# Groups of four over four score banks in the last key chunks, and late weights loaded and split before the fifth key stack is ready

## The chip, the cores and the metric

The kernel runs on one core of one Trainium2 chip. The metric is the device time of one execution in microseconds (us). Each engine of the core (TensorE or PE, VectorE or DVE, ScalarE or ACT, GpSimd or POOL, and SyncE or SP, which only issues transfers here) runs its own instruction list in order, and the lists are tied together by semaphores that the kernel sets by hand.

## The reference

One layer of a small perceiver, in float32, for 128 tokens of width 256. Three blocks follow each other, each added to its input:

- Cross attention from the 128 tokens to 2048 context rows (16 heads of 16), with an RMS norm, a mask over the context, an output projection (wo) and a sigmoid gate.
- A differential attention inside each token, across its heads: queries, keys and values from one weight (wqkv), two softmaxes subtracted with a learned factor, an RMS norm, an output projection (wo2) and a bias.
- A mixture of eight experts of width 512 (gate_up, down), the best two weighted per token.

```python
k = (memory_tokens @ wk.T); v = (memory_tokens @ wv.T)
attn = softmax(where(mask, q @ k * scale, -inf)); out = (attn @ v) @ wo.T
x = x + sigmoid(xn @ wg.T) * out
```

## The kernel before

Weights and activations that TensorE multiplies are split into a high part (rounded to the fast matmul type, fp32r) and a low part (the rest), so each product is three fast ones. Splitting a weight w costs a copy (hi) and a subtraction (lo). POOL does most of these: `wo`, `wqkv` and `wo2` on lines 496 to 500, then the experts' `gate_up` on lines 502 to 519. Expert 4 (`POOL_HI`) is shared: ACT makes the high parts of its two halves (line 371) and POOL the low ones (line 506).

Cross attention works over eight pairs of heads. For each pair there is a key stack of 98 rows: high and low keys, copied into place by three transfers from SP's queue (`load_stack`, line 252), and two constant rows written by POOL (`const_rows`, line 464). Stacks 4 to 7 lie where the context was, so they wait for the last value projection (`vproj`). TensorE first computes pieces of scores whose maximum DVE takes (`max_piece` line 639, `reduce_piece` line 985; 32 pieces), DVE joins the maxima, TensorE turns them (`turn_max`), ACT keeps them as a row of the query stack (`keep_max`), and then the pair's eight key chunks are scored in earnest.

The key loop is this second pass. Its unit is a chunk g, 64 in all (`CHUNKS`): `score(g)` is two matmuls into one PSUM bank, ACT takes the exponential into one of six buffers, and `weigh(g)` multiplies it with the values into an accumulator. 13 rounds, written out by hand, run four chunks and two maximum pieces each; they cover chunks 0 to 51 (`TAIL` = 52). Maxima use PSUM banks 0 to 3, scores banks 4 and 5, accumulators banks 6 and 7. The last 12 chunks have no maxima beside them and run in four groups of three over banks 4, 5 and 1. The accumulator of the last pair is in bank 2. When a pair's accumulator is finished, DVE copies it (`acc_s`), `sum_keys` adds its parts on TensorE, DVE divides (`normalise`), `turn_heads` transposes, ACT and DVE split the result (`keep_heads`, `keep_rest`), and the projection with wo follows. Pairs 0 to 3 and 4 to 7 form two halves; the second half's run ends the block:

```python
pe.wait_ge(acc_kept, 2)
sum_keys(4, 7)
weigh_until(done, CHUNKS)
keep_clock(1, 6)
pe.wait_ge(acc_kept, 3)
sum_keys(7, 8).then_inc(z_ready, 1)
```

After the projection DVE multiplies by the gate, adds the input, centres (`centre`, line 933: two inputs from SBUF, 128x256), and takes the mean square. POOL turns this into a reciprocal root (`root`), DVE and ACT split the transposed tokens, and then POOL does the second low part of expert 4 and its share of the next block. Before it can compute that root, POOL must be through with its low part of expert 4's first half, which waits (through the order of the list) for everything POOL was given before. `keep_clock(n)` issues n matmuls of no use, to keep TensorE busy.

SP's list sets the order of the transfers: stacks 0 to 3, then after the last value projection stacks 4 to 7, then wo, wqkv, wo2. It then waits until every stack has landed before it asks for the gate_up weights of experts 0, 1 and 2.

Of the kernel before, what the change touches and what calls it, by code (L numbers as in the profile page):

```python
# [29 lines left out]
T = 128  # L30
# [58 lines left out]
def perceiver_layer(nc, x, ctxT, mask2, cst, norm_w, wk, wv, wqg, wo, wqkv, wo2, bo, lams, wr, wgu, wdn, out):  # L89
    with ExitStack() as ctx:  # L90
# [126 lines left out]
        block = ctx.enter_context(nc.Block())  # L217

        def acc_place(p):
            return (2, slice(0, T)) if p == PAIRS - 1 else (6 + p // 4, slice((p % 4) * T, (p % 4 + 1) * T))  # L220

        def score_bank(g):
            return 4 + g % 2 if g < TAIL else (4, 5, 1)[(g - TAIL) % 3]

        def max_bank(p):
            return 7 if p <= PAIRS // 2 else 6
# [5 lines left out]
        @block.sync  # L232
        def _(sp):
            def load(dst, src, name):
                sp.dma_start(dst, src).then_inc(ld[name], 16)

            def load_context(i):
                sl = slice(i * BANK, (i + 1) * BANK)
                sp.dma_start(ctx_raw[:, :, sl], ctxT[:, :, sl]).then_inc(ld_ctx[i], 16)

            load(wk_s[:], wk, "wk")
            load_context(1)
            load(xs[:], x, "x")
            load_context(2)
            load(cs[:], cst, "cst")
            load_context(3)
            load(wqg_s[:], wqg, "wqg")
            load(nw[:], norm_w, "nw")
            load(mask_u8[ONES_ROW:MASK_ROW + 1, :], mask2, "mask")
            load(wv_s[:], wv, "wv")  # L250

            def load_stack(p):
                m, own = p // 4, slice(32 * (p % 4), 32 * (p % 4) + 32)
                for part, tile in enumerate((k_hi, k_hi, k_lo)):
                    sp.dma_start(stack(p)[32 * part:32 * part + 32].bitcast(F32),
                                 tile[own, m, :].bitcast(F32)).then_inc(kst_loaded[p], 16)

            sp.wait_ge(k_hi_done, 2 * KCH - 1)
            sp.wait_ge(k_lo_done, 2 * KCH - 1)
            load_stack(0)  # L260
            load_stack(1)
            for dst, src in ((bo_s, bo), (lam_s, lams), (wr_s, wr)):
                load(dst[:], src, "small")
            load_stack(2)
            load_stack(3)
            sp.wait_ge(k_hi_done, 2 * KCH)
            sp.wait_ge(k_lo_done, 2 * KCH)
            sp.wait_ge(vproj, KB)
            for p in range(4, PAIRS):
                load_stack(p)  # L270
            sp.dma_start(wo_s[:], wo).then_inc(ld["wo"], 16)
            sp.wait_ge(q_turned, 2)
            sp.dma_start(wqkv_s[:], wqkv).then_inc(ld["wqkv"], 16)
            sp.dma_start(wo2_s[:], wo2).then_inc(ld["wo2"], 16)

            def load_gate_up(e):
                sp.dma_start(gu_w[e][:], wgu[e]).then_inc(ld_gu[e], 16)

            def load_down(e):
                sp.dma_start(dn_w[e][:], wdn[e]).then_inc(ld_dn[e], 16)  # L280

            for p in range(PAIRS):
                sp.wait_ge(kst_loaded[p], 48)
            load_gate_up(0)
            load_gate_up(1)
            for e in range(2, 6):
                sp.wait_ge(scored, (e - 1) * CHUNKS // 4)
                load_gate_up(e)
            sp.wait_ge(weighed, CHUNKS)
            load_down(0)  # L290
            load_down(1)
            sp.wait_ge(pv_done, 1)
            load_gate_up(6)
            load_gate_up(7)
            for n in range(3):
                sp.wait_ge(gu_done, n + 1)
                load_down(2 * n + 2)
                load_down(2 * n + 3)
            sp.wait_ge(out_ready, 1)
            sp.dma_start(out, x2[:]).then_inc(out_saved, 16)  # L300
            sp.wait_ge(out_saved, 16)
# [3 lines left out]
        def _(act):  # L305
# [47 lines left out]
            def keep_heads(half):  # L353
                act.wait_ge(oT_ready, half + 1)
                nc.scalar.activation(oT_hi[:, half, :], ps[:, 3, half * T:(half + 1) * T], ACT.Copy).then_inc(oT_kept, 1)

            for g in range(CHUNKS):
                act.wait_ge(scored, g + 1)
                if g >= PT:
                    act.wait_ge(weighed, g - PT + 1)  # L360
                nc.scalar.activation(probs[g % PT][:], ps[:, score_bank(g), :], ACT.Exp).then_inc(expd, 1)  # L361
                if g % 8 == 6 and g // 8 + 1 < PAIRS:
                    keep_max(g // 8 + 1)
            keep_heads(0)
            act.wait_ge(lam_in, 2)
            nc.scalar.activation(lexp[:], lsum[:], ACT.Exp).then_inc(lam_exp, 1)

            def gate_up_hi(e):
                act.wait_ge(ld_gu[e], 16)
                for kc in range(KC):  # L370
                    nc.scalar.activation(gu_hi[e][:, kc, :], gu_w[e][:, kc, :], ACT.Copy).then_inc(gu_hi_done, 1)

            def down_hi(e):
# [2 lines left out]
                    act.wait_ge(qkv_done, 3)  # L376
                nc.scalar.activation(dn_hi[e][:], dn_w[e][:], ACT.Copy).then_inc(dn_hi_done, 1)  # L377

            gate_up_hi(POOL_HI)
            keep_heads(1)  # L380
            act.wait_ge(xT_ready, 2)
            nc.scalar.activation(x1T_hi[:], ps[:, 3, 0:C].rearrange("p (c t) -> p c t", c=KC), ACT.Copy).then_inc(xT_kept, 1)

# [62 lines left out]
        def _(pool):  # L446
            chain = [0]

            def link(ins):
                chain[0] += 1  # L450
                ins.then_inc(pchain, 1)
                pool.wait_ge(pchain, chain[0])
# [11 lines left out]
            def const_rows(p):  # L464
                r = slice(ONES_ROW, KROWS)
                nc.gpsimd.tensor_scalar(stack(p)[r], mask_u8[r, :], cs[r, C_KS:C_KS + 1], cs[r, C_KB:C_KB + 1],  # L466
                                        ALU.mult, ALU.add).then_inc(kst_const, 1)
                pool.wait_ge(kst_const, p + 1)
# [19 lines left out]
            pool.wait_ge(v_pads, 2)  # L488
            const_rows(2)
            const_rows(3)  # L490
            pool.wait_ge(vproj, KB)
            for p in range(4, PAIRS):
                const_rows(p)


            for name, w, hi, lo in (("wo", wo_s, wo_hi[:], wo_lo[:]), ("wqkv", wqkv_s, wqkv_hi[:], wqkv_lo[:]),
                                    ("wo2", wo2_s, wo2_hi[:], wo2_lo[:])):
                pool.wait_ge(ld[name], 16)
                link(nc.gpsimd.tensor_copy(hi, w[:]))
                nc.gpsimd.tensor_tensor(lo, w[:], hi.bitcast(F32), ALU.subtract).then_inc(w_split, 1)  # L500

            def gate_up_lo(e, parts=range(KC)):
                for kc in parts:
# [69 lines left out]
        def _(pe):  # L573
# [95 lines left out]
            def score(g):  # L669
                p, c = divmod(g, KB // 2)  # L670
                if g < 2:
                    pe.wait_ge(v_kept, KB - 1 + g)
                if 2 <= g < TAIL + 2:
                    pe.wait_ge(expd, g - 1)
                if g == TAIL + 2:
                    pe.wait_ge(piece_max, NPIECE)
                if g > TAIL + 2:
                    pe.wait_ge(expd, g - 2)
                if c == 0:
                    pe.wait_ge(mx_kept, p + 1)  # L680
                for n in range(2):
                    kb = 2 * c + n
                    last = nc.tensor.matmul(ps[:, score_bank(g), n * 2 * T:(n + 1) * 2 * T],  # L683
                                            stack(p)[0:KROWS, kb * P:(kb + 1) * P], qstack[0:KROWS, p, :, :],
                                            start=True, stop=True)
                last.then_inc(scored, 1)
# [68 lines left out]
                    turn_max((r + 1) // 2)  # L755
                weigh_until(max(0, g - LAG), g + 4 - LAG)

            done = TAIL - LAG
            for g in range(TAIL, CHUNKS, 3):
                if g == CHUNKS - 6:  # L760
                    pe.wait_ge(piece_max, NPIECE)
                    pe.wait_ge(acc_kept, 1)
                    sum_keys(0, 4).then_inc(z_ready, 1)
                if g == CHUNKS - 3:
                    turn_heads(0)
                for n in range(3):
                    score(g + n)
                if g == TAIL:
                    turn_max(PAIRS - 1)
                weigh_until(done, g)  # L770
                done = g
            pe.wait_ge(acc_kept, 2)
            sum_keys(4, 7)
            weigh_until(done, CHUNKS)
            keep_clock(1, 6)
            pe.wait_ge(acc_kept, 3)
            sum_keys(7, 8).then_inc(z_ready, 1)
            keep_clock(3, 6)
            turn_heads(1)
            keep_clock(3, 6)  # L780
            pe.wait_ge(w_split, 1)
            pe.wait_ge(oT_kept, 2)
            project_split(ps[:, 2, 0:C], oT_hi, oT_lo, wo_hi, wo_lo, slice(0, C), (oT_rest, 2)).then_inc(wo_done, 1)
# [117 lines left out]
        def _(dve):  # L901
# [125 lines left out]
            dve.wait_ge(weighed, CHUNKS - 8)  # L1027
            nc.vector.tensor_copy(acc_s[:, 4:7, :], ps[:, 7, 0:3 * T].rearrange("p (c t) -> p c t", c=3)).then_inc(acc_kept, 1)
            normalise(0)
            keep_rest(0)  # L1030
            dve.wait_ge(weighed, CHUNKS)
            nc.vector.tensor_copy(acc_s[:, 7, :], ps[:, 2, 0:T]).then_inc(acc_kept, 1)
            dve.wait_ge(lam_exp, 1)
            link(nc.vector.tensor_scalar(nlam[:], lexp[:, 1:2], lexp[:, 0:1], LAM_INIT, ALU.subtract, ALU.subtract))
            normalise(1)
# [200 lines left out]
```

## Time and profile before

| | us |
|---|---|
| median of three runs | 169.54 |
| lowest, highest | 169.31, 169.79 |
| the profiled execution | 169.37 |
| its span, first to last instruction | 167.6 |
| TensorE busy in the span | 158.4 (95%) |
| POOL busy | 114.6 (68%) |
| DVE busy | 110.2 (66%) |
| ACT busy | 88.9 (53%) |

The span leaves out 1.8 us that lie around the instructions in the profiled time. The shares are means over stages with different limits, and TensorE's share holds matmuls that only keep it busy. Times in the rows are counted from the start of the span.

### The profile page before, as it was taken

To read this page: it belongs to the slowest core of one execution; us is meant where nothing else is said; L and a number is where in the kernel's file an instruction comes from. 1 tells how busy PE (TensorE), PEld (TensorE's weight loads), DVE (VectorE), ACT (ScalarE), POOL (GpSimd) and SP (SyncE) were. 2 spreads that over 40 slices of the span, in tenths; PEclk is the share of its full clock that TensorE was granted. 3 is DMA by queue.
4 is the path that set the end of the run, shared out by engine and by line. 5 is a ranking of instruction groups with operands and counts; after the bars stand their busy time and mean duration, and the time that the engine had idled before them with its cause. 6 is when DMAs were issued, how large, how long until landed. Compare 5 with 4: busy or idle time off the path is not lost.

```text
span 167.6 us, 3388 instructions
## 1 busy us (share of the span) xinstructions
PE 158.4 (95%) x1354; PEld 132.5 (79%) x1354; DVE 110.2 (66%) x188; ACT 88.9 (53%) x158; POOL 114.6 (68%) x77
## 2 busy tenths in 40 slices
PE   7999999999999999999979798997999999999993
PEld 7976899987878888888768763396888788888893
DVE  0699697869978878886023769889444745334452
ACT  3495363368666877877675074050150499444440
POOL 1038999449500599999999799967931079999900
PEclk9999999999999999999999999999999999999999
DMA  5990099899999999015018300000191685000000
GB/s 163 313 340 0 4 188 191 191 215 215 221 223 238 357 405 401 29 31 223 4 12 355 134 8 0 0 0 0 35 405 65 239 291 223 4 0 0 0 4 31
DMA packets 6452, 24.11 MB, mean 144 GB/s; under 512 B 1314, under 2 KB 1826, under 8 KB 4644
## 3 DMA queue, kind: packets, MB, share of 16 engines
q1 hardware_dynamic: 6148, 23.37, 45.3%
q10 hardware_dynamic: 288, 0.52, 1.1%
q8 instruction: 11, 0.18, 0.4%
q14 instruction: 5, 0.04, 0.1%
HBM read 17.47 MB, written 0.13 MB: 105 GB/s over the span
## 4 chain that ended last, share of the span: by engine, by line
PE 76%; DVE 14%; POOL 4%; issue 2%; ACT 2%; DVEq 0%; POOLq 0%; ACTq 0%
PE ps L578 14%; PE ps L631 12%; PE ps L683 9%; PE ps L697 8%; PE ps L656 7%; PE ps L882 7%; PE ps L637 6%; PE ps L798 4%; DVE part_max L987 4%; PE ps L818 3%; PE ps L866 2%; POOL gate_up_lo L506 1%; PE ps L733 1%; POOL prod L530 1%; PE ps L623 1%
## 5 line engine op out<-in xcount | busy, mean ns | idle before, releaser
L987 DVE TENSOR_REDUCE part_max<-ps 128x1 f32<-128x1024 f32 x32 | 37.9, 1219 | 8.4 <-PE ps L656 8.4
L361 ACT ACTIVATE probs<-ps 128x512 f32<-128x512 f32 x64 | 35.4, 596 | 13.8 <-PE ps L683 13.5
L506 POOL TENSOR_TENSOR gate_up_lo<-gate_up,gate_up_hi 128x1024 fp32r<-128x1024 f32 x16 | 37.7, 2377 | 0.3
L511 POOL TENSOR_TENSOR down_lo<-down,down_hi 128x1024 fp32r<-128x1024 f32 x8 | 19.0, 2387 | 9.4 <-ACT down_hi L377 9.4
L697 PE MATMUL ps<-probs,vals 128*32 128x128 f32 x512 | 17.7, 276 | 0.0
L1174 DVE SCALAR_TENSOR_TENSOR th<-th,ps 128x512 f32<-128x512 f32 x8 | 5.5, 689 | 14.9 <-ACT th L425 14.9
L697 PEld LDWEIGHTS ps<-probs,vals 128*32 128x32 f32 x512 | 12.9, 109 | 2.4
L637 PE MATMUL ps<-cs 128*128 128x128 f32 x114 | 14.7, 276 | 0.0
L637 PEld LDWEIGHTS ps<-cs 128*128 128x128 f32 x114 | 13.8, 192 | 0.7 <-issue 0.7
L425 ACT ACTIVATE th<-ps,half_rstd 128x512 f32<-128x512 f32 x8 | 5.5, 688 | 12.5 <-PE ps L631 12.5
L683 PE MATMUL ps<-qstack,kstack_a 98*128 98x256 f32 x64 | 11.7, 300 | 0.2 <-ACT vals L349 0.2
L683 PEld LDWEIGHTS ps<-qstack,kstack_a 98*128 98x128 f32 x64 | 9.6, 188 | 2.7 <-ACT probs L361 0.8
L683 PE MATMUL ps<-qstack,kstack_b 98*128 98x256 f32 x64 | 11.3, 301 | 0.4 <-ACT qstack L339 0.4
L466 POOL TENSOR_SCALAR kstack_b<-mask_u,cs 2x2048 fp32r<-2x2048 uint8 x4 | 8.2, 2057 | 4.8 <-PE ps L578 4.6
L683 PEld LDWEIGHTS ps<-qstack,kstack_b 98*128 98x128 f32 x64 | 9.2, 189 | 2.4 <-ACT probs L361 1.3
L798 PE MATMUL ps<-prod,cs 128*128 128x512 f32 x22 | 10.2, 608 | 0.8 <-POOL prod L539 0.5
L349 ACT ACTIVATE vals<-ps 128x256 f32<-128x256 f32 x16 | 6.1, 384 | 7.8 <-PE ps L578 7.8
L631 PE MATMUL ps<-gate_up_hi,x1T_hi 128*128 128x512 f32 x32 | 10.2, 401 | 0.0
L656 PE MATMUL ps<-kstack_a,qstack 98*128 98x512 f32 x32 | 9.7, 403 | 0.3 <-DVE part_max L987 0.3
L631 PE MATMUL ps<-gate_up_lo,x1T_hi 128*128 128x512 f32 x32 | 9.9, 391 | 0.0
L631 PE MATMUL ps<-gate_up_hi,x1T_lo 128*128 128x512 f32 x32 | 9.9, 391 | 0.0
L798 PEld LDWEIGHTS ps<-prod,cs 128*128 128x128 f32 x22 | 3.8, 189 | 6.5 <-issue 2.0
(189 smaller groups left out, 351.9 us busy)
## 6 DMA issues: line engine op xcount, KB each, us to landing
gate_up<-in_wgu SPq DMA_DIRECT2D x8, 1024.0 KB, 7.3
down<-in_wdn SPq DMA_DIRECT2D x8, 512.0 KB, 4.3
kstack_a<-k_hi SPq DMA_DIRECT2D x8, 256.0 KB, 4.3
kstack_b<-k_hi SPq DMA_DIRECT2D x8, 256.0 KB, 5.3
ctx_raw<-in_ctxT SPq DMA_DIRECT2D x3, 512.0 KB, 6.7
kstack_a<-k_lo SPq DMA_DIRECT2D x4, 256.0 KB, 4.8
kstack_b<-k_lo SPq DMA_DIRECT2D x4, 256.0 KB, 5.1
wqkv_s<-in_wqkv SPq DMA_DIRECT2D x1, 768.0 KB, 6.6
```

What stands on the lines that cost most here:

```text
L361: nc.scalar.activation(probs[g % PT][:], ps[:, score_bank(g), :], ACT.Exp).then_inc(expd, 1)
L506: nc.gpsimd.tensor_tensor(gu_lo[e][:, kc, :], gu_w[e][:, kc, :], gu_hi[e][:, kc, :].bitcast(F32), ALU.subtract).then_inc(gu_lo_done, 1)
L511: nc.gpsimd.tensor_tensor(dn_lo[e][:], dn_w[e][:], dn_hi[e][:].bitcast(F32), ALU.subtract).then_inc(dn_lo_done, 1)
L578: last = nc.tensor.matmul(dst, a(kc), b(kc), start=(kc == 0 and n == 0), stop=(kc == KC - 1 and n == 2))
L631: last = nc.tensor.matmul(dst, a[:, kc, :], w[:, kc, cols], start=(n == 0 and kc == 0), stop=(n == 2 and kc == KC - 1))
L637: nc.tensor.matmul(ps[:, bank, 0:P], a, a, start=True, stop=True)
L656: last = nc.tensor.matmul(ps[:, 2 * (a % 2) + n, :], qstack[0:KROWS, p, j, :], stack(p)[0:KROWS, keys], start=True, stop=True)
L683: last = nc.tensor.matmul(ps[:, score_bank(g), n * 2 * T:(n + 1) * 2 * T], stack(p)[0:KROWS, kb * P:(kb + 1) * P], qstack[0:KROWS, p, :, : ...
L697: last = nc.tensor.matmul(ps[row:row + VW, *acc_place(p)], vals[:, kb, 2 * p + j, :], probs[g % PT][:, (2 * n + j) * T:(2 * n + j + 1) * T ...
L798: return nc.tensor.matmul(ps[:, 6 + half, :], ident, prod[buf][:, half * BANK:(half + 1) * BANK], start=first, stop=last)
L882: last = nc.tensor.matmul(ps[:, 0, 0:C], a[:, e % 2, ic * T:(ic + 1) * T], b[e][:, ic, :], start=(e == 0 and n == 0 and ic == 0), stop=(e ...
L987: nc.vector.tensor_reduce(part_max[:, a:a + 1], ps[:, 2 * (a % 2):2 * (a % 2) + 2, :], AX.XY, ALU.max).then_inc(piece_max, 1)
```

## The change

It has three parts.

1. The last 12 chunks run in three groups of four over banks 4, 5, 1 and 2, and the last pair's accumulator moves from bank 2 to bank 6. `score(54)` waits for 31 maxima and `score(55)` for all 32 (before: `score(54)` for all 32). `keep_max(7)` comes after the exponential of chunk 53 in place of 54. `sum_keys(0, 4)` stands after the last score. `turn_heads(0)` and `sum_keys(4, 7)` move behind the last `weigh`, one idle-filling matmul there goes, and DVE copies the last accumulator ahead of `keep_rest(0)`.
2. SP loads wo, wqkv and wo2 behind stack 3 and ahead of stack 4. POOL splits wo and wqkv as soon as the key projection is done and they are loaded, ahead of the constant rows of stacks 4 to 7, and splits wo2 behind those.
3. ACT makes the first high half of expert 4 before `keep_heads(1)` and the second behind it, where both stood before it.

```diff
-            return (2, slice(0, T)) if p == PAIRS - 1 else (6 + p // 4, ...)
+            return (6, slice(0, T)) if p == PAIRS - 1 else (6 + p // 4, ...)
-            return 4 + g % 2 if g < TAIL else (4, 5, 1)[(g - TAIL) % 3]
+            return 4 + g % 2 if g < TAIL else (4, 5, 1, 2)[(g - TAIL) % 4]
@@ SP
             load_stack(3)
+            sp.wait_ge(q_turned, 2)
+            for dst, src, name in ((wo_s, wo, "wo"), (wqkv_s, wqkv, "wqkv"), (wo2_s, wo2, "wo2")):
+                load(dst[:], src, name)
             sp.wait_ge(k_hi_done, 2 * KCH)
...
                 load_stack(p)
-            sp.dma_start(wo_s[:], wo).then_inc(ld["wo"], 16)
-            sp.wait_ge(q_turned, 2)
-            sp.dma_start(wqkv_s[:], wqkv).then_inc(ld["wqkv"], 16)
-            sp.dma_start(wo2_s[:], wo2).then_inc(ld["wo2"], 16)
@@ ACT
-                if g % 8 == 6 and g // 8 + 1 < PAIRS:
+                if g % 8 == (6 if g < TAIL else 5) and g // 8 + 1 < PAIRS:
                     keep_max(g // 8 + 1)
-            gate_up_hi(POOL_HI)
+            gate_up_hi(POOL_HI, (0,))
             keep_heads(1)
+            gate_up_hi(POOL_HI, (1,))
@@ POOL
             const_rows(3)
+            pool.wait_ge(kproj, 2 * KCH)
+            split(1, "wo", wo_s, wo_hi[:], wo_lo[:])
+            split(2, "wqkv", wqkv_s, wqkv_hi[:], wqkv_lo[:])
             pool.wait_ge(vproj, KB)
             for p in range(4, PAIRS):
                 const_rows(p)
-            for name, w, hi, lo in (("wo", ...), ("wqkv", ...), ("wo2", ...)):
-                pool.wait_ge(ld[name], 16)
-                link(nc.gpsimd.tensor_copy(hi, w[:]))
-                nc.gpsimd.tensor_tensor(lo, w[:], hi.bitcast(F32), ALU.subtract).then_inc(w_split, 1)
+            split(3, "wo2", wo2_s, wo2_hi[:], wo2_lo[:])
@@ TensorE, score
-                if g == TAIL + 2:
-                    pe.wait_ge(piece_max, NPIECE)
-                if g > TAIL + 2:
-                    pe.wait_ge(expd, g - 2)
+                if TAIL + 2 <= g < TAIL + 4:
+                    pe.wait_ge(piece_max, NPIECE - TAIL - 3 + g)
+                if g >= TAIL + 4:
+                    pe.wait_ge(expd, g - 3)
@@ TensorE, the end of the key loop (all of it after)
+            score_until(TAIL, TAIL + 4)
+            turn_max(PAIRS - 1)
+            weigh_until(TAIL - LAG, TAIL + 2)
+            score_until(TAIL + 4, TAIL + 8)
+            weigh_until(TAIL + 2, TAIL + 6)
+            score_until(TAIL + 8, CHUNKS)
+            sum_keys(0, 4).then_inc(z_ready, 1)
+            weigh_until(TAIL + 6, CHUNKS)
+            turn_heads(0)
             pe.wait_ge(acc_kept, 2)
             sum_keys(4, 7)
             pe.wait_ge(acc_kept, 3)
             sum_keys(7, 8).then_inc(z_ready, 1)
-            keep_clock(3, 6)
+            keep_clock(3, 4)
             turn_heads(1)
@@ DVE
             normalise(0)
+            dve.wait_ge(weighed, CHUNKS)
+            nc.vector.tensor_copy(acc_s[:, 7, :], ps[:, 6, 0:T]).then_inc(acc_kept, 1)
             keep_rest(0)
-            dve.wait_ge(weighed, CHUNKS)
-            nc.vector.tensor_copy(acc_s[:, 7, :], ps[:, 2, 0:T]).then_inc(acc_kept, 1)
```

## Rows read from the trace of the kernel before

**Rows 1.** The page: TensorE's granted clock in 40 slices, tenths of full speed.

```profile
PEclk9999999999999999999999999999999999999999
```

**Rows 2.** The chain that ended last, 50 to 93 us: start, us, what.

```profile
50.79 0.46 PE ps L683 x4
51.25 1.01 PE ps L697 x32
...
82.23 1.03 PE ps L733 x8
...
89.14 0.42 PE ps L637 x2
...
90.10 0.18 DVE den L1003
```

**Rows 3.** Timeline of TensorE, 48 to 92 us: start, us, instruction, count.

```profile
52.77 1.09 PE L656 MATMUL ps<-kstack_b,qstack 98*128 98x512 f32 x4
...
78.07 1.05 PE L683 MATMUL ps<-qstack,kstack_b 98*128 98x256 f32 x6
78.97 0.38 PE L665 MATMUL ps<-cs,row_max 128*97 128x128 f32 x2
...
80.73 0.71 PE L683 MATMUL ps<-qstack,kstack_b 98*128 98x256 f32 x4 [0.38 <-ACT qstack L339]
...
85.71 0.33 PE L739 MATMUL ps<-cs,o 128*128 128x128 f32 x1 [0.88 <-DVE o L1005]
```

**Rows 4.** Timeline of ACT, 77 to 89 us.

```profile
78.61 1.57 ACT L361 ACTIVATE probs<-ps 128x512 f32<-128x512 f32 x3 [0.61 <-PE ps L683]
80.21 0.38 ACT L339 ACTIVATE qstack<-ps 1x256 fp32r<-1x256 f32 x1
...
88.01 2.02 ACT L371 ACTIVATE gate_up_hi<-gate_up 128x1024 fp32r<-128x1024 f32 x2
```

**Rows 5.** Timeline of DVE, 76 to 130 us, with both centrings (L933).

```profile
76.21 2.36 DVE L987 TENSOR_REDUCE part_max<-ps 128x1 f32<-128x1024 f32 x2 [0.76 <-PE ps L656]
78.61 0.21 DVE L996 TENSOR_SCALAR row_max<-part_max 128x1 f32<-128x1 f32 x1
...
93.60 1.16 DVE L933 SCALAR_TENSOR_TENSOR h<-xsum,x 128x256 f32<-128x256 f32 x1
...
124.41 0.42 DVE L933 SCALAR_TENSOR_TENSOR h<-xsum,x 128x256 f32<-128x256 f32 x1
```

**Rows 6.** Timeline of POOL, 30 to 97 us.

```profile
35.73 8.53 POOL L466 TENSOR_SCALAR kstack_b<-mask_u,cs 2x2048 fp32r<-2x2048 uint8 x4 [4.55 <-PE ps L578]
...
58.21 1.47 POOL L499 CAST wqkv_hi<-wqkv_s 128x1536 fp32r<-128x1536 f32 x1 [1.66 <-DMA wqkv_s<-in_wqkv]
59.76 3.50 POOL L500 TENSOR_TENSOR wqkv_lo<-wqkv_s,wqkv_hi 128x1536 fp32r<-128x1536 f32 x1
...
65.12 2.02 POOL L517 CAST gate_up_hi<-gate_up 128x1024 fp32r<-128x1024 f32 x2
...
89.81 4.67 POOL L506 TENSOR_TENSOR gate_up_lo<-gate_up,gate_up_hi 128x1024 fp32r<-128x1024 f32 x2
95.32 0.29 POOL L460 TENSOR_SCALAR rstd<-msq 128x1 f32<-128x1 f32 x1 [0.84 <-DVE msq L937]
```

**Rows 7.** Transfers issued by SP, 33 to 54 us: start, time in issue.

```profile
33.71 1.27 SPq L255 DMA_DIRECT2D kstack_a<-k_lo  x1
...
53.80 0.33 SPq L277 DMA_DIRECT2D gate_up<-in_wgu  x1
```

**Rows 8.** Issues: KB each and median us from issue to landing (gate_up: at 119.7 us).

```profile
kstack_b<-k_lo SPq DMA_DIRECT2D x4, 256.0 KB, 5.1
wqkv_s<-in_wqkv SPq DMA_DIRECT2D x1, 768.0 KB, 6.6
...
gate_up<-in_wgu SPq DMA_DIRECT2D x1, 1024.0 KB, 4.9
```

**Rows 9.** Stretch 58 to 66 us: busy times, clock, DMA share, GB/s.

```profile
58.00:66.00 8.00, 8.00 (x124) 6.74 (x117) 6.64 (x10) 5.74 (x12) 7.63 (x5) 1.00 1.00 416
```

More of the change, by code:

```diff
@@ L219, in acc_place @@
         def acc_place(p):
-            return (2, slice(0, T)) if p == PAIRS - 1 else (6 + p // 4, slice((p % 4) * T, (p % 4 + 1) * T))
+            return (6, slice(0, T)) if p == PAIRS - 1 else (6 + p // 4, slice((p % 4) * T, (p % 4 + 1) * T))
         def score_bank(g):
-            return 4 + g % 2 if g < TAIL else (4, 5, 1)[(g - TAIL) % 3]
+            return 4 + g % 2 if g < TAIL else (4, 5, 1, 2)[(g - TAIL) % 4]
         def max_bank(p):
@@ L366, in _, with gate_up_hi @@
             nc.scalar.activation(lexp[:], lsum[:], ACT.Exp).then_inc(lam_exp, 1)
-            def gate_up_hi(e):
+            def gate_up_hi(e, parts=range(KC)):
                 act.wait_ge(ld_gu[e], 16)
-                for kc in range(KC):
+                for kc in parts:
                     nc.scalar.activation(gu_hi[e][:, kc, :], gu_w[e][:, kc, :], ACT.Copy).then_inc(gu_hi_done, 1)
@@ L490, in _, with split @@
             const_rows(3)
+            def split(n, name, w, hi, lo):
+                pool.wait_ge(ld[name], 16)
+                link(nc.gpsimd.tensor_copy(hi, w[:]))
+                nc.gpsimd.tensor_tensor(lo, w[:], hi.bitcast(F32), ALU.subtract).then_inc(w_split, 1)
+                pool.wait_ge(w_split, n)
+            pool.wait_ge(kproj, 2 * KCH)
+            split(1, "wo", wo_s, wo_hi[:], wo_lo[:])
+            split(2, "wqkv", wqkv_s, wqkv_hi[:], wqkv_lo[:])
             pool.wait_ge(vproj, KB)
@@ L493, in _ @@
                 const_rows(p)
-            for name, w, hi, lo in (("wo", wo_s, wo_hi[:], wo_lo[:]), ("wqkv", wqkv_s, wqkv_hi[:], wqkv_lo[:]),
-                                    ("wo2", wo2_s, wo2_hi[:], wo2_lo[:])):
-                pool.wait_ge(ld[name], 16)
-                link(nc.gpsimd.tensor_copy(hi, w[:]))
-                nc.gpsimd.tensor_tensor(lo, w[:], hi.bitcast(F32), ALU.subtract).then_inc(w_split, 1)
+            split(3, "wo2", wo2_s, wo2_hi[:], wo2_lo[:])
             def gate_up_lo(e, parts=range(KC)):
@@ L756, in _, with score_until @@
                 weigh_until(max(0, g - LAG), g + 4 - LAG)
[L758 to L771, printed above, removed]
+            def score_until(first, end):
+                for g in range(first, end):
+                    score(g)
+            score_until(TAIL, TAIL + 4)
[7 more added lines that the diff above has]
+            turn_heads(0)
             pe.wait_ge(acc_kept, 2)
             sum_keys(4, 7)
-            weigh_until(done, CHUNKS)
-            keep_clock(1, 6)
             pe.wait_ge(acc_kept, 3)
             sum_keys(7, 8).then_inc(z_ready, 1)
-            keep_clock(3, 6)
+            keep_clock(3, 4)
             turn_heads(1)
-            keep_clock(3, 6)
+            keep_clock(3, 4)
             pe.wait_ge(w_split, 1)
```

## The prediction

> **What bounds the kernel now.** I read the page first, then the chain that ended last, then the timelines of each engine where the change acts. The granted clock is at its full level in all 40 slices [rows 1], so no part of the time is a clock to be won or lost. In the 13 rounds TensorE is busy all the time (8.00 of 8 us in the stretch shown [rows 9]), and the change leaves its list there alone. From 78.07 us, where the last 12 chunks begin, it is different: TensorE waits for ACT's row of maxima (0.38), later for DVE's division (0.88) [rows 3]. The groups of three hold it back in turn. The reader is to see one number in the chain: the second division (den) starts at 90.10 [rows 2], and the work behind it (division, turning, projection, residual, centring) hangs on it.
>
> Two other things bear on what the tail can give. POOL is at work without a gap from 65.12 on the experts' weights: it ends its low part of expert 4 at 89.81 + 4.67 = 94.48 and then waits 0.84 us for the mean square [rows 6]. So only 0.84 us of slack lie between POOL and the chain. And the same centring of 128x256 takes 1.16 us at 93.60 and 0.42 us at 124.41 [rows 5]. The long one ends at 94.76, 0.28 us after POOL's subtraction ended. I read it as DVE held until POOL is done: 0.74 us on the chain.
>
> **Part 1, the tail.** I lay the new list out from 78.07 with prices from the rows: a score is 2 matmuls, four scores 1.0 us (two cost 0.46), a weighing 1.01 / 4 = 0.25, `sum_keys` over eight steps 1.03 [rows 2], a turning 0.3 [rows 3], an exponential every 0.49 us and 0.60 from start to end (three in 1.57) [rows 4].
>
> Scores 52 and 53 as before. 54 needs maximum 31, done at about 77.4; 55 needs the last one, at 78.57 [rows 5], seen by TensorE at about 78.85 and just in time. The four scores end at 79.1. The turning needs the joined maximum of 78.82 [rows 5], so it starts at 79.1 against 78.97 before and ends near 79.4. ACT runs exponentials 52 and 53 until 79.70, then keeps the row at 79.72 to 80.10; before it did so at 80.21 to 80.59 [rows 4]. TensorE weighs 50 to 53 until 80.4 and finds the row ready: the 0.38 us wait is gone.
>
> Then ACT has exponential 54 at 80.12, 55 at 80.61, and one every 0.49. Score 58 needs 54 and score 59 needs 55 (over at 81.2), so four scores from 80.4 end at 81.65. Weighings 54 to 57 end at 82.7, with 57 waiting for its exponential. Scores 60 to 63 follow, 63 held by exponential 59 until about 83.4, and end at 83.7. `sum_keys(0, 4)` ends at 84.73. The last exponential starts at 84.6 and is over at 85.2, before its weighing at 86.0. Six weighings end at 86.25 (before: 89.14, where the next matmuls stand in the chain).
>
> What has been moved behind them now counts in full: `turn_heads(0)` 0.31 and `sum_keys` over eight steps 1.03. DVE's division for it is over at about 85.5, and its copy of the last accumulator (86.3 to 86.6) lies under the turning and `sum_keys(4, 7)`. `keep_rest(0)` and the lambda step come next on DVE, from about 86.9 to 87.5, with `keep_heads(0)` before them on ACT; they lie under `sum_keys` with 0.1 to 0.2 us to spare. The second division then starts at 87.65. The tail gains 90.10 - 87.65 = 2.45 us. Bounds: without any wait on exponentials 0.5 more (2.95); with the weights of a hand-over of 0.2 us at four changes of kind, 0.8 less (1.65). The near bound is the rows' own: their prices for four scores and four weighings already hold such changes, so I take 2.45.
>
> Part 3 is hidden: ACT makes the first high half (2.02 / 2 = 1.0 us [rows 4]) from about 86.9 to 87.9, and `keep_heads(1)` is due near 88.7. Both halves would end at 88.9, 0.2 us too late; so the edit is worth 0.2 us that would otherwise be lost.
>
> **Part 2, loads and POOL.** SP's last issue for stack 3 ends at 34.98 [rows 7]; the weights are asked for there. wqkv is the second, issued near 36.5, and 6.6 us to landing [rows 8] gives 43.1. POOL has split wo by then (asked for 1.5 us sooner; a third of wqkv's size and so of its 5.0 us), splits wqkv by 43.1 + 1.47 + 3.50 + 0.1 = 48.2, and writes the rows of stack 4 until 50.3 (8.53 / 4 = 2.1 each) [rows 6]. TensorE asks for them at 52.77, its first matmul on the second array of stacks [rows 3]: 2.5 us of slack. Each stack then serves four pieces over two rounds, and a round takes about 3 us (two times two scores 0.9, four weighings 1.0, two pieces 1.09 [rows 2, 3]); the rows cost 2.1 each, so the first is the tight one. The last rows end at 56.5 and wo2 is split near 58.3.
>
> The stacks come later. The three weights are 1280 KB; at 416 GB/s [rows 9] that is 3.15 us in the queue, ahead of stack 4. Stack 4 lands near 46 (asked 39, 5.1 to 5.5 to landing [rows 8]), due 52.8: hidden. The first gate_up is issued when the last stack has landed, at 53.80 before [rows 7], so at about 57.0 after, but now onto an empty queue: 4.9 us to landing, as for the one at 119.7 [rows 8]. That is 61.9, later than wo2's split, and is where POOL starts: 65.12 - 62.0 = 3.1 us sooner. Bounds: 2.4 if the weights hold the queue for as long as the stacks' own pace allows, 3.7 if they fit in its gaps. POOL's list from there takes 94.48 - 65.12 = 29.36 us, so it ends at 91.4. Expert 4's first high half, which it needs near 89.0, is there at 87.9.
>
> **The sum.** With the tail alone, the mean square would come 2.45 us sooner while POOL still ended at 94.48: only 0.84 us could be had. With part 2, centring is asked for at 93.60 - 2.45 = 91.15. Unhindered it ends at 91.57; held by POOL it ends 0.28 behind 91.4, at 91.7. Before it was 94.76. So the chain gains about 3.05 us, 2.45 from the tail and 0.6 from centring that no longer waits so long. Everything behind it (root, transposed tokens, products, experts) hangs on this chain alone and moves along; its transfers (down 0 and 1, expert 5) are released by the tail and move too. The profiled execution took 169.37, span and surroundings; 169.37 - 3.05 = 166.3. It lies 0.17 below the median, so 166.4 on the median's scale, between the two.
>
> The rule for this is in the Trainium skill, "SBUF — State Buffer", section "Who interferes with whom": a DVE instruction with two inputs in SBUF blocks fully while a GpSimd instruction that reads SBUF holds the shared port. The trace agrees, with 1.16 against 0.42 us; without it the same sum would be 2.45 and the time 166.9.
>
> **The rivals.**
> A (66%): as above, a gain of 2.3 to 3.6 us, 165.9 to 167.2.
> B (17%): POOL or the tail gives less. If the gate_ups land no sooner, POOL still ends at 94.48 and the gain is 0.84: 168.6. Against it speaks that weights of the same size merely change places with the stacks, and that before POOL waited for wqkv (1.66 us [rows 6]), not for gate_up. If the hand-overs cost 0.8 more, 167.2 to 167.5.
> C (7%), the other side: the rows of stack 4 come late. POOL's new wait for wqkv stands ahead of them, and TensorE's maxima, and all behind, wait on them. It begins to cost when wqkv lands after 45.6 in place of 43.1, and makes the whole slower when it lands after 48.7: a loss of 1 us (170.5) would need 49.7, 13 us from issue, twice what the row shows.
> D (5%): no change. The tail is won and lost again, the wait for stack 4 eating 3 us, or the moved `sum_keys` and turning costing more than counted: 169.5.
> E (5%): more than 3.6 us, if POOL is 3.7 us or more ahead and the tail runs without waits: 165.7.
>
> **How the numbers follow.** The time is A's, 166.4. The range, 165.8 to 168.0, takes in A, its bounds of hand-overs and of the queue, and half of B. A difference under 0.3% (0.5 us) could not be told from none. Faster by more: A, B and E with little taken off, 0.90. Same: 0.05. Slower: 0.05.
>
> **What would show it.** In the new trace, the second den (L1003) should start near 87.6, ACT's last group of four exponentials should end near 85.2, POOL's constant rows of stack 4 should end near 50.3 with no idle time of TensorE before the first `kstack_b` piece, gate_up's first cast should start near 62, and centring should be done near 91.7, in 0.4 to 0.6 us. POOL idle before its root by less than 0.3 us, with a den that came in time, would show POOL to be the bound. A wait of TensorE near 52.8 for POOL would make it wrong by rival C.

## The result, and the profile of the changed kernel

The changed kernel takes 167.74 us (median of 12 runs, 166.85 to 168.72), the kernel before 169.52 (12 runs, 168.11 to 169.83). The ratio is 0.9911, 95% interval 0.9887 to 0.9935: 0.9% faster, some 1.5 us of 169.5. Timed again among the experiments it gave 0.9923 (0.9893 to 0.9953). The forecast was a gain of 3.05 us: the sign is right and the median lies in the range, but the size is about twice too large. The profiled execution took 166.96, the second fastest of the 12, so its own gain of 2.41 us (169.37 - 166.96) flatters the median. In experiments 6 and 7 one execution of six lay over 1.5% above the lowest of its kernel and is left out of the times given there.

The chain that ended last, in the changed kernel (start, us, what), answers to [rows 2]:

```profile
77.58 1.14 PE ps L686 x8
78.72 0.22 PE ps L668 x2
78.95 1.01 PE ps L700 x32
79.96 1.25 PE ps L686 x8
81.20 1.01 PE ps L700 x32
82.21 1.15 PE ps L686 x8
83.36 0.84 PE ps L736 x8
84.20 1.45 PE ps L700 x48
85.64 0.26 PE ps L742
85.90 0.85 PE ps L736 x8
...
86.85 0.18 DVE den L1003
...
90.35 1.87 DVE h L933
```

The rows of the tail stand in the order of the layout, 0.5 us sooner from the start, because the 13 rounds ahead of them ended sooner (first score of the tail at 77.5, before at 78.07). The second den comes at 86.85 against 90.10: there the chain is 3.25 us ahead. Then one row takes part of it back. Centring lasts 1.87 us; before it was 1.16, and unhindered it is 0.42 [rows 5].

POOL's timeline in the changed kernel (start, us, instruction, and in brackets the idle time before it and what ended it) answers to [rows 6]:

```profile
43.45 1.46 POOL L493 CAST wqkv_hi<-wqkv_s 128x1536 fp32r<-128x1536 f32 x1 [1.26 <-DMA wqkv_s<-in_wqkv]
44.99 3.47 POOL L494 TENSOR_TENSOR wqkv_lo<-wqkv_s,wqkv_hi 128x1536 fp32r<-128x1536 f32 x1
48.56 8.52 POOL L465 TENSOR_SCALAR kstack_b<-mask_u,cs 2x2048 fp32r<-2x2048 uint8 x4
...
62.48 2.02 POOL L520 CAST gate_up_hi<-gate_up 128x1024 fp32r<-128x1024 f32 x2 [3.34 <-DMA gate_up<-in_wgu]
...
84.93 7.00 POOL L509 TENSOR_TENSOR gate_up_lo<-gate_up,gate_up_hi 128x1024 fp32r<-128x1024 f32 x3
92.77 0.29 POOL L459 TENSOR_SCALAR rstd<-msq 128x1 f32<-128x1 f32 x1 [0.84 <-DVE msq L937]
```

POOL's list from the first gate_up cast to the low part of expert 4 runs without a gap, 62.48 to 91.93: 29.45 us (before 29.36). It starts only when the first gate_up has landed, 3.34 us after POOL was ready for it. Centring ends at 92.21, 0.28 us behind POOL's end, as before (94.76 behind 94.48). So the chain went ahead by 3.25 us and POOL's end by only 2.55, and POOL decides.

The transfer queue shows why gate_up is no earlier. SP's last issues in the changed kernel (the row of gate_up begins when the last stack has landed), which answer to [rows 7]:

```profile
51.09 1.23 SPq L255 DMA_DIRECT2D kstack_b<-k_lo  x1
57.59 3.06 SPq L275 DMA_DIRECT2D gate_up<-in_wgu  x4
```

and four stretches of 1 us (busy times of PE, PEld, DVE, ACT, POOL; then clock, DMA share, GB/s):

```profile
55.00:56.00 1.00, 1.00 (x10) 0.95 (x7) 0.45 (x2) 0.67 (x2) 0.97 (x1) 1.00 0.24 90
56.00:57.00 1.00, 1.00 (x7) 0.84 (x6) 0.75 (x1) 0.67 (x3) 1.00 (x1) 1.00 0.17 57
57.00:58.00 1.00, 1.00 (x34) 0.81 (x32) 1.00 (x2) 1.00 (x2) 0.85 (x3) 1.00 0.00 0
58.00:59.00 1.00, 1.00 (x14) 0.84 (x7) 0.81 (x2) 0.37 (x2) 1.00 (x1) 1.00 0.61 82
```

The reader is to see the hole: from 55 to 58.5 us the transfer engines are nearly idle. A few last packets of the stacks still move until 57, and SP waits for their landing, which it sees at 57.5. Before, wo, wqkv and wo2, and from 53.80 gate_up behind them, filled this stretch (the DMA share from 53 to 58 was 0.84 or more in each us). The three weights were moved ahead of the stacks, and nothing took their place. The page's issues for the stacks (KB each, median us from issue to landing) answer to [rows 8], where the low parts took 5.1:

```profile
kstack_b<-k_hi SPq DMA_DIRECT2D x8, 256.0 KB, 6.8
kstack_b<-k_lo SPq DMA_DIRECT2D x4, 256.0 KB, 8.6
```

### The profile page after: what moved, and what is told of

Read it like the earlier page. It is cut to its first block, busy times and chain, and to the rows that moved or that the text cites. A ratio compares the mean times of both kernels' runs of the same rounds, so it can differ in the third digit from the quotient of the medians.

```text
span 165.0 us, 3386 instructions
## 1 busy us (share of the span) xinstructions
PE 156.8 (95%) x1352; PEld 132.3 (80%) x1352; DVE 109.9 (67%) x188; ACT 88.8 (54%) x158; POOL 114.6 (69%) x77
## 4 chain that ended last, share of the span: by engine, by line
PE 83%; DVE 9%; POOL 4%; ACT 1%; issue 1%; DVEq 0%; POOLq 0%
PE ps L581 14%; PE ps L634 12%; PE ps L686 11%; PE ps L700 10%; PE ps L659 9%; PE ps L882 7%; PE ps L640 6%; PE ps L798 4%; PE ps L818 3%; PE ps L866 2%; POOL gate_up_lo L509 1%; POOL prod L533 1%; DVE h L933 1%; PE ps L668 1%; PE ps L626 1%
## 5 line engine op out<-in xcount | busy, mean ns | idle before, releaser
L640 PE MATMUL ps<-cs 128*128 128x128 f32 x112 | 14.2, 275 | 0.0
L520 POOL CAST gate_up_hi<-gate_up 128x1024 fp32r<-128x1024 f32 x8 | 8.1, 1046 | 3.3 <-DMA gate_up<-in_wgu 3.3
```

Source lines behind the costliest of these rows:

```text
L640: nc.tensor.matmul(ps[:, bank, 0:P], a, a, start=True, stop=True)
```

## The experiments

Each is timed beside the kernel before on the same chip; ratios are to it, with 95% intervals. "The changed kernel" is the base unless the text says otherwise.

**1. Parts 1 and 3 alone** (loads and splits as before).

```diff
-            sp.wait_ge(q_turned, 2)
-            for dst, src, name in ((wo_s, wo, "wo"), (wqkv_s, wqkv, "wqkv"), (wo2_s, wo2, "wo2")):
-                load(dst[:], src, name)
...
+            sp.dma_start(wo_s[:], wo).then_inc(ld["wo"], 16)
+            sp.wait_ge(q_turned, 2)
+            sp.dma_start(wqkv_s[:], wqkv).then_inc(ld["wqkv"], 16)
+            sp.dma_start(wo2_s[:], wo2).then_inc(ld["wo2"], 16)
```

> Parts 1 and 3 alone, with loads and splits as before. Theory 1 (DVE's centring, L933, is held until POOL ends the low part of expert 4's first half; POOL's list sets the time): POOL still ends near 94.5 us, the second den comes near 87.3, centring lasts near 4 us instead of 1.16, and the chain gains only what POOL's slack allows, 0.84 us or less: 168.6 to 168.9. Theory 2 (the tail's own gain was smaller than 2.45 us and POOL has little to do with it): the time is that of the changed kernel, 167.3 to 167.9, with the den near 88.

169.23 us, ratio 0.9991 (0.9958 to 1.0024): no change that can be told from none; 168.6 to 168.9 was expected. DVE's timeline in it:

```profile
87.59 0.17 DVE L1002 TENSOR_SCALAR den<-ps 128x8 f32<-128x8 f32 x1 [0.19 <-PE ps L735]
...
91.08 1.26 DVE L932 SCALAR_TENSOR_TENSOR h<-xsum,x 128x256 f32<-128x256 f32 x1
92.38 2.47 DVE L936 CUSTOM_DVE_ANT_0 junk<-h 128x256 f32<-128x256 f32 x1
```

The den is 2.5 us ahead, and only 0.38 us of this reach the root (94.94 for 95.32). Theory 1 holds in what it says of the bound, and missed twice in detail. The hold is not one long centring of 4 us: DVE got in between two of POOL's subtractions, centring was held by the first (1.26) and the mean square by the second (2.47, for 0.42). And the last 0.84 us are not slack to be had: when the mean square is the one held, the root starts 0.38 us behind POOL's end in place of 0.84, so at most 0.46 us could be gained.

**2. Part 2 alone** (on the kernel before).

```diff
+            sp.wait_ge(q_turned, 2)
+            for dst, src, name in ((wo_s, wo, "wo"), (wqkv_s, wqkv, "wqkv"), (wo2_s, wo2, "wo2")):
+                load(dst[:], src, name)
...
+            split(1, "wo", wo_s, wo_hi[:], wo_lo[:])
+            split(2, "wqkv", wqkv_s, wqkv_hi[:], wqkv_lo[:])
             pool.wait_ge(vproj, KB)
```

> Part 2 alone, with the tail as before. Theory 1: POOL's list ends 2.5 us sooner, near 92, before centring is asked for at 93.6, so centring falls from 1.16 to 0.42 us and the kernel gains about 0.7 us: 168.8. Theory 2: no change from before, 169.5.

168.22 us, ratio 0.9924 (0.9891 to 0.9957): a gain of 1.2 to 1.3 us, where 0.7 was expected. The whole change gained 1.5 to 1.8 in its first timing (by the ratio and by the medians) and 1.2 to 1.3 in its second. Centring took 0.42 us at 92.94, POOL having ended at 92.48, as theory 1 said. The 0.5 us over its 0.7 come from the rounds: the den is at 89.46, where it was 90.10. The cause is in DVE's timeline of the kernel before:

```profile
42.65 1.62 DVE L1021 CUSTOM_DVE_ANT_0 junk<-lam_s 128x8 f32<-128x8 f32 x1
...
44.29 2.35 DVE L987 TENSOR_REDUCE part_max<-ps 128x1 f32<-128x1024 f32 x2
```

and in the changed kernel:

```profile
42.56 0.16 DVE L1021 CUSTOM_DVE_ANT_0 junk<-lam_s 128x8 f32<-128x8 f32 x1
...
43.33 2.36 DVE L987 TENSOR_REDUCE part_max<-ps 128x1 f32<-128x1024 f32 x2 [0.52 <-PE ps L659]
```

A product of 8 columns from two SBUF inputs took 1.62 us while POOL wrote constant rows (35.73 to 44.26 [rows 6]), and 0.16 us in the changed kernel and in this run, where POOL sat waiting for wqkv (until 43.45 in the changed kernel). It held up the maxima and, through them, TensorE: between 42 and 50 us one weight load of TensorE waited 0.8 us for a maximum in the kernel before, and none did in the changed kernel.

**3. The same product moved, in the kernel before**, to test that.

```diff
-                if a == 9:
+                if a == 13:
```

> The kernel before, with DVE's two small products of the lambda vectors (128x8, two SBUF inputs, 1.62 us where POOL writes constant rows) moved four maxima later, where POOL sits idle. If their hold is what shifted the rounds (first piece on the second array of stacks at 52.77 before, 52.21 after the change): 0.16 us for that product and a gain of 0.5 to 0.6 us: 168.9. If the shift came from elsewhere (loads, constant rows): 169.5.

169.26 us, ratio 0.9991 (0.9962 to 1.0020). The expectation of 168.9 was wrong. The product did take 0.16 us (at 48.2), and the den came at 88.80 in place of 90.10. Most of these 1.30 us were there before the product: SP asked for stack 2 at 28.52 in this execution and at 29.27 in that of the kernel before, 0.75 sooner. The other 0.55 us are the product's, and about what the loads alone gave (0.61, counted from the same transfer). But centring then took 1.47 us: POOL's end decided here too. The hold on this product is shown; that its removal gains time by itself is not, because the kernel before was already at POOL's bound.

**4. POOL relieved by 2.36 us.** The low part of expert 4's first half moves to where POOL sits idle.

```diff
             pool.wait_ge(w_split, 3)
-            gate_up_lo(4, (0,))
...
             root(2, msq[:, 1:2], 1.0, LN_EPS)
+            gate_up_lo(4, (0,))
@@ TensorE
-                pe.wait_ge(gu_lo_done, KC * (e + 1))
+                pe.wait_ge(gu_lo_done, KC * (e + 2 if e == 4 else e + 1))
```

> The changed kernel, with POOL's low part of expert 4's first half (2.36 us) moved behind its third root, where POOL sits idle. Theory 1: POOL ends near 89.6 in place of 91.9, centring near 90.4 is no longer held (0.42 in place of 1.87 us) and the time falls by 1.45 us against the changed kernel: about 166.2, and its spread from run to run shrinks. Theory 2: no change, 167.7.

166.07 us, ratio 0.9800 (0.9757 to 0.9843), and on a second occasion, below, 0.9809. DVE's timeline in it:

```profile
86.91 0.17 DVE L1003 TENSOR_SCALAR den<-ps 128x8 f32<-128x8 f32 x1 [0.19 <-PE ps L736]
...
90.40 0.42 DVE L933 SCALAR_TENSOR_TENSOR h<-xsum,x 128x256 f32<-128x256 f32 x1
```

The den is where it was in the changed kernel (86.85), and centring is free. Theory 1 holds: with POOL out of the way the whole is 3.3 us below the kernel before. Of these the move of the low part is worth 0.5 to 0.7 us in the kernel before itself (experiment 8), which leaves 2.6 to 2.8 for the change. The spread was to shrink: it was 1.3 us in 6 runs, against 1.9 in 12 of the changed kernel, too few to say.

> The changed kernel with the low part moved, once more, beside the two above on one chip: 166.1, 0.980 of before.

166.08 us, ratio 0.9809 (0.9784 to 0.9835), centring 0.52 us.

**5. POOL burdened by 1.05 us**, the other way.

```diff
             split(3, "wo2", wo2_s, wo2_hi[:], wo2_lo[:])
+            pool.wait_ge(ld_gu[0], 16)
+            link(nc.gpsimd.tensor_copy(gu_hi[0][:, 0, :], gu_w[0][:, 0, :]))
```

> The changed kernel, with one more high copy (1.05 us, done twice) at the head of POOL's work on gate_up. Theory 1: POOL's list ends 1.1 us later, near 93.0, centring and mean square wait that much longer, and the time rises by 0.8 to 1.1 us against the changed kernel: about 168.7. Theory 2 (POOL is not the bound): no change.

169.05 us, ratio 0.9965 (0.9934 to 0.9995), against 168.11 and 0.9923 for the changed kernel on the same chip: 0.9 us more by the medians, 0.7 by the ratios, for 1.05 us of work. The two intervals (0.9934 to 0.9995 and 0.9893 to 0.9953) overlap at their edges, so the size is loose.

> The changed kernel itself, beside the others on the same chip: 167.7, 0.991 of before, with a spread near 1 us from run to run. If the arrival of the first gate_up sets that spread, the profiled span and POOL's first cast move together.

168.11 us, ratio 0.9923. Its profiled execution (168.09) shows the slower side of the same kernel: gate_up asked for at 58.77 and cast from 63.77, POOL's end at 93.38, and the hold on the mean square:

```profile
90.73 0.43 DVE L933 SCALAR_TENSOR_TENSOR h<-xsum,x 128x256 f32<-128x256 f32 x1
91.20 2.47 DVE L937 CUSTOM_DVE_ANT_0 junk<-h 128x256 f32<-128x256 f32 x1
```

Between the two profiled executions of one kernel, POOL's first cast moved by 1.29 us (62.48, 63.77) and the time by 1.13 (166.96, 168.09). 0.37 us of both lies ahead of all that was changed: SP asked for stack 2 at 29.31 in the first and at 29.68 in the second.

**6. Centring with one input in PSUM.**

```diff
-            add_and_sum(x1[:], ps[:, 2, 0:C], xs[:], 0)
-            centre(x1c[:], x1[:], 0).then_inc(xn_ready, 1)
+            x1p = ps[:, 2, C:2 * C]
+            add_and_sum(x1p, ps[:, 2, 0:C], xs[:], 0)
+            centre(x1c[:], x1p, 0).then_inc(xn_ready, 1)
```

> The changed kernel, with the first residual kept in PSUM, so that centring has one input in SBUF (the sum) in place of two, and the mean square behind it still reads SBUF alone. Theory 1 as a lock on the second SBUF input: centring takes 0.42 us while POOL is still at work, TensorE's turning starts 1.4 us sooner, and the mean square takes over the wait until POOL ends near 91.9; the root starts near 92.3 in place of 92.8, a gain of 0.4 to 0.5 us: 167.2. Theory 3 (DVE is slowed by any read of SBUF beside POOL): centring stays near 1.9 us and the time at 167.7.

167.14 us, ratio 0.9859 (0.9809 to 0.9909). The interval overlaps that of the changed kernel (0.9893 to 0.9953 in its second timing), so a gain over it is not shown. DVE's timeline in it:

```profile
90.65 0.42 DVE L933 SCALAR_TENSOR_TENSOR h<-xsum,ps 128x256 f32<-128x256 f32 x1
91.11 1.82 DVE L937 CUSTOM_DVE_ANT_0 junk<-h 128x256 f32<-128x256 f32 x1
```

POOL was at work until 92.64 (85.65 + 6.99), centring took 0.42 us beside it, and the mean square, whose two inputs are the same tile in SBUF, was held until 92.93. That is theory 1 in its narrow form, and against theory 3. The Trainium skill, "SBUF — State Buffer", section "Who interferes with whom", says that a DVE instruction with at most one SBUF input, outside the two-port modes, does not contend with GpSimd. The trace agrees, 0.42 us beside a POOL subtraction.

**7. gate_up asked for sooner.** The low parts of stacks 5 to 7 go last, and the first gate_up waits only for the high ones.

```diff
+            load_stack(4)
+            for p in range(5, PAIRS):
+                load_stack(p, end=2)
+            for p in range(5, PAIRS):
+                load_stack(p, first=2)
...
-                sp.wait_ge(kst_loaded[p], 48)
+                sp.wait_ge(kst_loaded[p], 32)
             load_gate_up(0)
```

> The changed kernel, with the low parts of stacks 5 to 7 loaded last and the first gate_up asked for when only the high parts have landed (it overwrites the high keys alone). Theory 1, with the arrival of the first gate_up as what starts POOL's list: POOL starts near 59.2, right behind wo2's split, in place of 62.5, and ends near 88.7; centring is not held, and the time falls by 1.45 us, as with the low part moved: about 166.2. Theory 4 (a transfer out of turn costs TensorE a wait for stack 5, due at 58.6, or the low parts now come late): part of that is lost, 166.5 to 167.5.

166.78 us, ratio 0.9850 (0.9808 to 0.9891), against 168.11 and 0.9923 for the changed kernel on the same chip: faster, but not by the way expected. In its profiled execution gate_up was asked for at 56.27 and cast at 62.67, no sooner than in the changed kernel's 62.48: the high parts of the last stacks took some 8 us to land, and gate_up, behind the low parts, another 6.3. The expected 59.2 was wrong. That execution was among the slower ones; the spans range from 163.8 to 165.7 us, and no trace of a short one was taken. Why the edit gains is not shown.

**8. The tail's worth with POOL out of the way**: the low part moved, without the tail (base: experiment 2), and without either (base: the kernel before).

> Part 2 with the tail as before, and the same low part moved. In part 2 alone centring is not held in its profile (POOL ends 92.5, centring is asked for at 92.9), so little is left to gain: 168.0 to 168.2. Beside the changed kernel with the same move (166.1) this gives what the tail is worth with POOL out of the way: 2.0 to 2.5 us if the second den's time (89.46 against 86.91) carries through.

> The kernel before, with POOL's low part of expert 4's first half moved behind the third root. If POOL's list already set the time of the kernel before (centring 1.16 us, root 0.84 us behind POOL's end), POOL now ends near 92.1, before centring is asked for at 93.6: centring 0.42 us, a gain of 0.74 us, 168.6. If only the changed kernel is so bound: 169.4.

168.10 us, ratio 0.9925 (0.9899 to 0.9951), and 168.76 us, 0.9961 (0.9938 to 0.9984). The first against 166.08 on the same chip makes the tail (with part 3) worth 2.0 us. The second shows that the kernel before was held too: moving the low part alone gives 0.4%, 0.5 us by the medians and 0.7 by the ratio (expected 0.74), with centring at 0.42.

**9. The hole filled in part**: wo2 behind stack 7, the low part moved.

```diff
-            for dst, src, name in ((wo_s, wo, "wo"), (wqkv_s, wqkv, "wqkv"), (wo2_s, wo2, "wo2")):
+            for dst, src, name in ((wo_s, wo, "wo"), (wqkv_s, wqkv, "wqkv")):
...
                 load_stack(p)
+            load(wo2_s[:], wo2, "wo2")
```

> The changed kernel with the low part moved, and wo2 (256 KB) loaded behind stack 7 in place of ahead of stack 4. The stacks come 0.6 us sooner and the transfer fills part of the time in which SP waits for the last stack. If the arrival of gate_up still matters, POOL's list starts 0.3 to 0.6 us sooner, but centring is free already: no change in time, 166.1.

165.80 us, ratio 0.9780 (0.9749 to 0.9812), the fastest here, against 166.08: a difference inside the intervals. gate_up was asked for at 57.46 and cast at 62.43, against 59.19 and 64.08 in the run beside it. But 0.64 us of that was there when SP asked for stack 2 (29.31 against 29.95), and the changed kernel's own first execution, which starts alike (29.31), had 57.59 and 62.48. The hole stays too: the DMA share is 0.53, 0.22 and 0.04 in the three us from 55. Neither that the edit brings POOL forward nor that it gains time is shown.

## Why the prediction was right and wrong

One table holds the cause. For eight of the fourteen profiled executions: where POOL was through with expert 4's first low half (or its last part before the root), which instruction its last subtraction held, when the root started, and the time.

| kernel | POOL's end | held | root | time |
|---|---|---|---|---|
| before | 94.48 | centring 1.16 | 95.32 | 169.37 |
| tail alone | 94.56 | mean square 2.47 | 94.94 | 169.21 |
| before, POOL relieved | 90.71 | none | 94.57 | 168.56 |
| loads alone | 92.48 | none | 93.93 | 168.11 |
| changed, + 1.05 us | 93.98 | mean square 2.46 | 94.36 | 168.63 |
| changed, again | 93.38 | mean square 2.47 | 93.77 | 168.09 |
| changed | 91.93 | centring 1.87 | 92.77 | 166.96 |
| changed, POOL relieved | 90.44 | none | 91.46 | 165.48 |

In every row the time less the root's start is 74.0 to 74.3 us, and wherever something is held the root starts 0.84 us (centring) or 0.38 to 0.39 us (mean square) behind POOL's end. The other six executions keep to the same figures within 0.1 us.

**Right.** That POOL and not the tail would bound the changed kernel's end was in the sum ("centring ... held by POOL it ends 0.28 behind"), with the 0.28 us; the bound is shown from both sides (relieved, 1.9 to 2.1 us less by the ratios; burdened, 0.7 to 0.9 more, loosely). The tail: the rows of the chain follow the layout within 0.3 us once its start is moved, so the 0.8 us of hand-overs in its far bound did not appear; with POOL out of the way the tail is worth 2.0 us, 2.45 forecast. The waits expected to go (for ACT's row, for DVE's division) are gone. The order of POOL's splits: wqkv ready at 43.45 for 43.1, constant rows of stack 4 from 48.56 to 50.6 for 50.3, no wait of TensorE for them (stack 4 itself landed at 49.4 for 46, still ahead of its use at 52.21). Rivals C and D did not happen. What part 3 is worth by itself no run separates.

**Wrong: the step "The first gate_up is issued when the last stack has landed, at 53.80 before [rows 7], so at about 57.0 after ... That is 61.9".** It took the weights' 3.15 us as a plain shift and the stacks' landing as 5.1 to 5.5 us. In the changed kernel the low part of stack 7 was asked for only 2.5 us later (51.09 for 48.59), but took 6.4 us from issue to landing, and that of stack 6 8.2. For stack 7's low part that is 5.1 to 5.3 us in the four profiled executions with the old load order, and 6.3 to 7.5 in the eight with the new. gate_up was asked for at 57.59 and 58.77 in the two of the changed kernel, and at 58.44 in the burdened one. Its landing of 4.8 us on an empty queue was right (4.9 forecast).

In the eight profiled executions with this load order (the changed kernel twice, the loads alone, and what is built on them) the first cast came at 62.48 to 64.08, median 63.26, where 62.0 was forecast, and at POOL's bound each us of that is a us of the time: POOL's end 63.26 + 29.4 = 92.7, the root 0.38 or 0.84 later, the time another 74.2, which is 167.3 to 167.7. That is the missing 1.3 us, with a little from the next point in the 74.2. It was in rival B in kind ("If the gate_ups land no sooner") but priced only at its far end.

Why the stacks land later in the new order the trace shows in part. The low parts of stacks 4 to 7 took 10.0, 8.9, 8.2 and 6.4 us to land (before 5.3, 5.1, 4.8 and 5.1): longest right behind the weights, and shorter with each stack. So part of the weights' delay was still there at stack 7, on top of the later request. POOL's constant rows, which now fall at 48.56 to 57.08, do not explain it: stack 4 was slow before they began, and in the kernel before stacks 4 and 5 landed in 5.0 to 5.7 us beside them. Why the delay of 1280 KB is more than the 3.15 us counted, no run separates.

**Wrong: "The span leaves out 1.8 us", taken as unchanged.** The time outside the span was 1.8 us in the kernel before (at most 1.9 in 65 timed executions), and 2.0 in the median of the changed kernel, up to 3.0. All runs with the tail but experiment 7 have 1.95 to 2.1 in the median, and all without it 1.8. That is 0.2 us that the forecast did not have. The profiled execution has it too: root to end 74.19 for 74.05 before. With the 0.5 us by which its centring ended late (92.21 for 91.7) it makes up the 0.64 us between 3.05 and 2.41. What lies in that time no trace shows.

**Wrong: the price of the tail alone, 0.84 us.** The prediction's own reading, centring held until 0.28 us behind POOL's end, leaves nothing of it; the tail alone gave a ratio of 0.9991, and its root came 0.38 us sooner. Rival B's 168.6 rests on the same price.

**Missed without harm:** part 2's 0.55 us in the rounds, which came from DVE's product of 8 columns, no longer held by POOL. With POOL as the bound they add nothing, and the 0.8 us by which the den came sooner than forecast (86.85 for 87.65) went into a longer hold. **A wrong sign to look for:** POOL idle before its root by less than 0.3 us was to show POOL as the bound. It was idle for 0.84 and 0.39 us in the changed kernel's two executions, and was the bound all the same, since the held instruction and the mean square lie between its end and the root.

## What to carry to other kernels

An engine that shows idle time just before the critical step can still set the time, if its last instruction holds another engine; look for one instruction with two different durations, and for what the other engine ended just before. When loads are moved out of a stretch, ask what fills it: a queue that runs dry while the issuer waits for the last packets starts the next transfer late, and the lateness varies from run to run. A gain on one of two chains that end together should be priced with the other one's end as the cap, spread included.

## What the runs showed of the hardware

- A DVE instruction with two inputs in SBUF waits for the POOL instruction under way, and ends 0.28 to 0.30 us behind it for 128x256 (eight executions). Every POOL instruction concerned reads and writes SBUF; one that only writes was not tried. Two reads of the same tile count as two inputs (the mean square, 2.47 for 0.42 us), as does a one-column sum spread over the row beside a tile (centring). One input in SBUF and one in PSUM is free (centring, 0.42).
- The hold does not scale with the work held: a product of 128x8 took 1.62 us in place of 0.16 beside POOL's writing of two rows, which ended at 44.26 where the product ended at 44.27.
- DVE can get in between two POOL instructions of one list and then be held by the next: 1.26 and 2.47 us in succession, in the tail alone. In the three executions in which it did, POOL's next subtraction took 2.54 us in place of 2.35 to 2.37.
